# Norm chain on other engines, tables before the first root, 13 + 2 warm-ups, Silu in the last FFN run

## The chip, the cores and the metric

The kernel runs on the 8 NeuronCores of one Trainium2 chip. The 16 sequences are shared out, two to a core; weights go to all cores, and the cores don't talk to each other. The metric is the device time in microseconds of the slowest core. Of each core five engines are named here: TensorE (PE), VectorE (DVE), ScalarE (ACT), GpSimd (POOL) and SyncE (SP, which starts all DMAs of data).

## The reference

x is 16 x 256 x 128, float32. The layer is a "macaron": FFN, attention, FFN, each behind a layer norm without gain.

```python
x = x + 0.5 * ffn(layernorm(x))      # the same FFN weights both times
x = x + attention(layernorm(x))
x = x + 0.5 * ffn(layernorm(x))

layernorm(x) = (x - mean) / sqrt(var + 1e-5)             # over 128 channels
ffn(x): scores = softmax(x @ gate_w); the two largest of 8, divided by their sum -> w
        y = sum_e w[e] * ((silu(x @ w_gate[e]) * (x @ w_up[e])) @ w_down[e])   # e of 8, 128 -> 256 -> 128
        y + (silu(x @ ws_gate) * (x @ ws_up)) @ ws_down                        # the shared expert
attention: 16 query heads and 4 key/value heads of width 8, RMS norm of q and k, a rotary turn,
        v gated by a sigmoid; each head is split in two halves with a causal softmax of their own,
        joined as a1 - lambda a2 and a1 + lambda a2, then @ Wo.T
```

All eight experts are computed for every token and weighed, with weight 0 where an expert was not chosen.

## The kernel before

**Stages.** A core has two sequences (BATCH = 2) of 256 tokens. That gives four FFN runs, numbered 0 to 3 (run f is sequence f % 2; runs 0 and 1 come before attention, 2 and 3 after it), two attentions and six norms, numbered l = 0 to 5: norms 0 and 1 feed FFN runs 0 and 1, norms 2 and 3 the attentions, 4 and 5 runs 2 and 3. An FFN run has nine experts; `c = 9 f + n` counts them through. The shared one comes first in runs 0 to 2 and last in run 3.

**A norm** is a chain over four engines. `stats` and `moments` (VectorE, lines 864 and 871) give mean and variance per token; `lifted` (VectorE, 878 and 879) gives minus the mean and variance plus epsilon; `power` (GpSimd, 642 and 643) raises the latter to -1/2 and multiplies the former by it; `normed` (ScalarE, 717) writes x * rstd - mean * rstd, two activations of 128x128. Then `turn_x` (TensorE, 1196) transposes it into PSUM, `x_hi` (ScalarE, 723) rounds it to the short float format of the fast matmul, and `x_lo` (VectorE, 883) keeps the remainder. Each product of x with weights is three matmuls (lines 1188 to 1190: hi by hi, hi by lo, lo by hi), so weights are split likewise, once: `split_hi` (ScalarE, 700) and `split_lo` (VectorE, 847), for each of the nine experts as its DMA lands.

**The gate.** `logits` on TensorE, then some twenty small VectorE operations (lines 888 to 973; the order of equals needs the table `before`, made by `make_ranks`), a transpose, and `spread` (1225), which needs the table `pick` and lays the weight of each expert out over all rows; `keep_spread` (735) copies it to `w_all`.

**An expert** is `gate_proj` and `up_proj` (six matmuls of 256 columns each, into one bank each), an activation, `hidden` (VectorE, 989, activation times up), `weigh` (VectorE, 998, times the token's weight, not for the shared expert) and `down_proj` (1257, four rows of matmuls in full float32). In runs 0 and 1 the activation is ScalarE's Silu (746), which also frees the gate's bank. In runs 2 and 3 (TANH_RUNS) it is Tanh (744), since Tanh lies in the same function table as the softmax's Exp, and VectorE forms (1 + tanh) * gate in `silu_mul` (980); only this frees the bank: the next `gate_proj` waits for `g_read`. `hidden` has three buffers, so expert c's waits for the down projection of c - 3.

**Fixed fills.** GpSimd makes the identity matrix, fills `qs`, `ks`, `v1` and `kb` with constants (`clear_q`, `clear_v`, `clear_k`), and makes the tables (`make_ranks`: eight small fills, `before` and `pick` in one step). `warm_up(0)` on TensorE is ten matmuls of 128x512 on the identity, `warm_up(1)` five more behind the first `turn_x`.

**What sets the order.** Every engine runs a fixed list of steps in order; semaphores tie them. The lists come from `plan()`, run when the program is built: a greedy simulation in which each step has a duration (PARTS), perhaps an earliest date (`at`, CLEARED, LOADED) and a rank, the length of the way from it to the end plus a constant for its stage (AHEAD) and its kind (PREFER). An engine that is free takes, among the steps that could start within PATIENCE of the earliest, the one of the highest rank; it never idles while something can start. The dates exist in the plan alone: on the chip an engine takes the next step of its list as soon as its semaphores allow. Five PSUM banks are shared out by the same simulation.

Of the kernel before, what the change touches and what calls it, by code (L numbers as in the profile page):

```python
# [65 lines left out]
PREFER = {
    "add_att": 4.8, "add_y": 5.5, "all_odds": -1.7, "balance": -0.8, "below_one": 104, "best_two": 1.1,
    "causal": 8, "choose": -0.1, "clear_k": -21.7, "clear_q": -8.8, "clear_v": -31.1, "combine": -5.7,
    "compare": 1.3, "count": 5, "denominators": -11.5, "down_proj": -125.7, "exp": 7.7, "gate_max": 6.4,
    "gate_proj": -96.4, "gate_tanh": -1.2, "gated_v": -21.7, "guess": -34.8, "hidden": -42.8, "inverse": -16.4,  # L70
    "invert_two": 5.5, "keep_o": -0.4, "keep_qkv": -19.8, "keep_spread": 0.2, "keep_w": -8.3, "less_max": -50.1,
    "lifted": -0.8, "load_table": -6.5, "logits": 0.6, "lower": -0.4, "make_gain": -13.2, "make_ident": 19.4,
    "make_lambda": 20.1, "make_mask": -1.4, "make_ranks": 59.7, "make_rotary": 23.4, "mean_sq": 2.6, "mix": -4,
    "moments": 0.3, "newton": 1.8, "normalise": -23.7, "normed": -73.4, "odds": -0.7, "out_proj": 5.2,
    "place_k": -10.8, "place_q": 11.6, "place_q2": -0.4, "power": 6.8, "project": 0.2, "raise_two": 29.5,
    "rotate": 2, "row_max": -15.7, "scale_heads": 8.9, "score_max": -51.3, "scores": -5.1, "shift": -6.5,
    "shift_hi": -36.3, "silu": 14, "silu_mul": -42, "split_att_hi": 24.1, "split_att_lo": 4.4, "split_gate_hi":
    17, "split_gate_lo": 0.2, "split_hi": 9.7, "split_lo": -64.8, "spread": 5.3, "stack": 6, "stack_hi": -93,
    "stats": -2.3, "sum_two": 13.7, "times_lambda": 13.7, "turn_k": 2.4, "turn_o": -63.6, "turn_q": -155.5,
# [1344 lines left out]
```

## Time and profile before

| | |
|---|---|
| timed runs | 181.25, 181.33, 180.35 us; median 181.25 |
| the profiled execution | 180.73 us; span of the slowest core (core 1) 179.0 us, of the quickest 176.8 |
| TensorE, matmuls | 164.5 us busy (92%), 1079 instructions |
| TensorE, weight loads | 131.0 (73%) |
| VectorE | 135.8 (76%), 427 |
| ScalarE | 94.3 (53%), 192; among them two table loads of 1.28, at 0.81 (Silu) and 77.41 (Exp) |
| GpSimd | 53.3 (30%), 123 |

```profile
PE   6429999999999988989998999999999999999992
DVE  0464879864568996999996999866768989887870
ACT  3246456213942219578789667769845251362210
POOL 7979200000249202086450605725500100000000
```

Each digit is the busy share of one engine in a fortieth of the span, 4.5 us, in tenths; 9 stands for 90% or more. The ends of matmuls are modelled, so a 9 of TensorE may still hide short waits: the distance between the starts of two matmuls tells them. A line of the trace gives start, duration, engine, line of the kernel, operation, what it writes and reads, the shape and how many were merged, and in brackets the idle time of the engine just before it with what ended it.

### The profile page before, as it was taken

Reading aid. Unit: us, or ns where it says so; the run is one execution under the profiler, and the core shown is the slowest. Engines: PE = TensorE matmul, PEld = TensorE weight load, DVE = VectorE, ACT = ScalarE, POOL = GpSimd, SP = SyncE. Lnnn points to the kernel's source line nnn. Section 1 sums busy time; section 2 is a strip of 40 time slices with the busy share of each in tenths; the row PEclk is TensorE's granted clock in tenths of the full one; section 3 lists DMA queues with packets and bytes.
Section 4 is the critical chain, followed back from the end, with each engine's and each line's share of the span. In section 5 each row is a group of like instructions: output and inputs, shape, how many; then the busy total and the mean of one; then the engine's idle time right before and its main releaser. Section 6 shows DMA issues by size and latency. Waiting matters only on the chain.

```text
span 179.0 us, 3368 instructions; the slowest of 8 cores (176.8 to 179.0 us)
## 1 busy us (share of the span) xinstructions
PE 164.5 (92%) x1079; PEld 131.0 (73%) x1079; DVE 135.8 (76%) x427; ACT 94.3 (53%) x192; POOL 53.3 (30%) x123
## 2 busy tenths in 40 slices
PE   6429999999999988989998999999999999999992
PEld 5129898998999965445664577568768998999981
DVE  0464879864568996999996999866768989887870
ACT  3246456213942219578789667769845251362210
POOL 7979200000249202086450605725500100000000
PEclk9999999999999999999999999999999999999998
DMA  4996000000000000000000000000000000010001
GB/s 81 265 305 237 8 0 5 0 0 0 5 0 2 4 2 0 0 0 0 4 0 2 4 0 0 4 2 0 4 0 2 0 4 0 0 29 4 0 0 29
DMA packets 2688, 4.48 MB, mean 25 GB/s; under 512 B 368, under 2 KB 1520, under 8 KB 2672
## 3 DMA queue, kind: packets, MB, share of 16 engines
q1 hardware_dynamic: 2672, 4.27, 8.3%
q8 instruction: 9, 0.15, 0.4%
q14 instruction: 7, 0.06, 0.1%
HBM read 4.01 MB, written 0.26 MB: 24 GB/s over the span
## 4 chain that ended last, share of the span: by engine, by line
PE 50%; ACT 2%; DVE 1%; issue 1%; DVEq 0%; ACTq 0%
PE bank L1257 9%; PE bank L1188 6%; PE bank L1190 5%; PE bank L1189 5%; PE bank L1328 4%; PE bank L1317 4%; PE bank L1343 4%; PE bank L1316 3%; PE bank L1331 2%; PE bank L1357 2%; PE bank L1347 2%; PE bank L1225 1%; ACT kb L769 1%; PE bank L1292 1%; ACT q L777 1%
## 5 line engine op out<-in xcount | busy, mean ns | idle before, releaser
L1188 PE MATMUL bank<-x_hi,w_hi 128*128 128x256 f32 x144 | 47.9, 332 | 0.4 <-ACT act_g L746 0.4
L1189 PE MATMUL bank<-x_hi,w_lo 128*128 128x256 f32 x144 | 41.0, 285 | 0.0
L1190 PE MATMUL bank<-x_lo,w_hi 128*128 128x256 f32 x144 | 41.0, 284 | 0.0
L1257 PE MATMUL bank<-hid,w_raw 128*128 128x256 f32 x144 | 36.7, 380 | 0.2 <-DVE hid L998 0.2
L1092 DVE TENSOR_REDUCE mx<-bank 128x4 f32<-128x512 f32 x48 | 31.0, 683 | 4.3 <-PE bank L1317 4.0
L989 DVE TENSOR_TENSOR hid<-act_g,bank 128x512 f32<-128x512 f32 x36 | 24.6, 683 | 11.1 <-PE bank L1190 8.8
L684 POOL TENSOR_SCALAR_AFFINE_SELECT probs<-probs 128x256 f32<-128x256 f32 (+1 forms) x48 | 22.9, 486 | 26.4 <-ACT probs L794 25.2
L1188 PEld LDWEIGHTS bank<-x_hi,w_hi 128*128 128x128 f32 x144 | 28.0, 194 | 3.6 <-issue 1.3
L1189 PEld LDWEIGHTS bank<-x_hi,w_lo 128*128 128x128 f32 x144 | 28.1, 195 | 0.7
L1190 PEld LDWEIGHTS bank<-x_lo,w_hi 128*128 128x128 f32 x144 | 27.9, 194 | 0.0
L794 ACT ACTIVATE probs<-bank 128x512 f32<-128x512 f32 x48 | 26.4, 604 | 1.9 <-PE bank L1331 1.0
L1257 PEld LDWEIGHTS bank<-hid,w_raw 128*128 128x128 f32 x144 | 24.7, 189 | 3.1 <-DVE hid L998 0.6
L1317 PE MATMUL bank<-kb,q 128*128 128x512 f32 x48 | 23.4, 525 | 0.0
L998 DVE TENSOR_TENSOR hid<-hid,w_all 128x512 f32<-128x512 f32 x32 | 21.9, 686 | 0.6
L744 ACT ACTIVATE act_g<-bank 128x512 f32<-128x512 f32 x18 | 10.8, 602 | 19.0 <-PE bank L1190 18.9
L746 ACT ACTIVATE act_g<-bank 128x512 f32<-128x512 f32 x18 | 10.8, 597 | 18.5 <-PE bank L1190 13.2
L642 POOL TENSOR_TENSOR rstd<-rstd,minus_half 128x2 f32<-128x2 f32 x6 | 4.2, 701 | 50.1 <-DVE rstd L879 50.1
L980 DVE SCALAR_TENSOR_TENSOR act_g<-act_g,bank 128x512 f32<-128x512 f32 x18 | 12.3, 685 | 4.6 <-ACT act_g L744 4.4
L1316 PE MATMUL bank<-mask_b,ident_b 128*128 128x512 bf16 x32 | 12.3, 385 | 1.3 <-ACT kb L769 0.5
L1328 PE MATMUL bank<-q,kb 128*128 128x512 f32 x32 | 12.4, 430 | 0.4 <-ACT q L785 0.3
L1317 PEld LDWEIGHTS bank<-kb,q 128*128 128x128 f32 x48 | 9.3, 193 | 1.3 <-issue 1.1
L735 ACT COPY w_all<-bank 128x512 f32<-128x512 f32 x16 | 8.5, 595 | 3.2 <-PE bank L1225 3.2
(153 smaller groups left out, 251.6 us busy)
## 6 DMA issues: line engine op xcount, KB each, us to landing
w_raw<-in_experts_dram SPq DMA_DIRECT2D x9, 384.0 KB, 9.4
x_sb<-in_x_dram SPq DMA_DIRECT2D x2, 128.0 KB, 4.1
out_dram<-x_sb SPq DMA_DIRECT2D x2, 128.0 KB, 1.9
wa_raw<-in_att_w_dram SPq DMA_DIRECT2D x1, 176.0 KB, 10.1
small<-in_small_dram SPq DMA_DIRECT2D x1, 28.0 KB, 3.1
```

The lines of the kernel that those rows point to most:

```text
L684: g.affine_select(out=v, in_=v, compare_op=ALU.is_ge, fill=0.0, base=0, pattern=pat, channel_multiplier=-1).then_inc(causal_done, 1)
L794: read_bank(s.activation(probs[:, hp % 2, j, :], ps_of("mix", b, u)[:], ACT.Exp, scale=float(HALF) ** -0.5), "mix", b, u)
L989: v.tensor_tensor(hid[:, c % 3, :], act_g[:, c % 2, :], u_ps[:], ALU.mult).then_inc(hid_done, 1)
L998: v.tensor_tensor(hv, hv, wv, ALU.mult).then_inc(weighed_dve, 1)
L1092: read_bank(v.tensor_reduce(mx[:, b, c, half, rep, :], ps_of("scores", b, u)[:].rearrange("p (r k) -> p r k", r=KVH), AX.X, ALU.max), "sco ...
L1188: t_.matmul(o, a_hi, m_hi, start=start, stop=False)
L1189: t_.matmul(o, a_lo, m_hi, start=False, stop=False)
L1190: return t_.matmul(o, a_hi, m_lo, start=False, stop=stop)
L1257: ins = t_.matmul(y_ps[:, 0:SEQ], w_raw[:, e, 2, k], hid[:, c % 3, m], start=n == 0 and h == 0, stop=n == NE - 1 and h == 1)
L1316: t_.matmul(o, ident_b[:], mask_b[:], start=True, stop=False)
L1317: t_.matmul(o, q1[:, half, rep, qt * P:(qt + 1) * P], kb[:, b, half, :, kt * P:(kt + 1) * P], start=not diagonal, stop=True).then_inc(unit ...
L1328: ins = t_.matmul(o[:], kb[:, b, half, j, 0:P], q2[:, half, i0:i0 + 2, :], start=True, stop=True)
```

## The change

Seven things. The diff is cut; constants of the plan that only shift ranks are left out but for some.

1. Epsilon is now added by GpSimd, and `lifted` is gone. `moments` itself signals GpSimd.
2. `normed` goes from ScalarE to VectorE: (x - mean) * rstd, two operations of 128x128 that take the mean and rstd per token.
3. The table `pick` is a step of its own (`make_pick`), tables may start at 0.8 us of the plan instead of 4.0, and the first clear of qs at 9.0 instead of 0.6.
4. Warm-ups are 13 and 2 instead of 10 and 5, with a planned length that follows their number.
5. The last FFN run uses Silu.
6. WEIGH_BY_VECTOR is written out; it is the same list (all but the shared expert).
7. AHEAD, PREFER, PATIENCE, durations and dates of the plan are new, so any step may have another place in its engine's list.

```diff
-TANH_RUNS = (2, 3)
+TANH_RUNS = (2,)
-WARM_UP = (10, 5)
-PATIENCE = 0.09
+WARM_UP = (13, 2)
+WARM_MATMUL = 0.215
+PATIENCE = 0.08
-AHEAD = (-308.7, -464.8, -40.9, -35.1, -24.5, -43.8)      # FFN 0, 1, attention 0, 1, FFN 2, 3
+AHEAD = (-1794.9, -1800.8, 6.8, 8.4, 158.6, 2389.4)
 PREFER = {
-    "down_proj": -125.7, "gate_proj": -96.4, "normed": -73.4, "turn_q": -155.5, "weigh_v": -184.7, "power": 6.8,
+    "down_proj": -177,   "gate_proj": -166.5, "normed": -2.9, "turn_q": -6,     "weigh_v": 5.1,    "power": 28.9,
...
-CLEARED = {"q": (0.6, 20.0), "v": (0.6, 60.0), "k": (20.0, 30.0), "mask": 50.0}
-LOADED = {"x": 5.2, "small": 4.5, "expert": 6.4, "next": 1.75, "att": 21.5}
+CLEARED = {"q": (9.0, 20.0), "v": (0.6, 60.0), "k": (20.0, 30.0), "mask": 50.0}
+LOADED = {"x": 5.0, "small": 4.7, "expert": 6.95, "next": 1.5, "att": 21.5}
...
-    step(G, "make_ranks", at=4.0)
+    step(G, "make_ranks", at=0.8)
+    step(G, "make_pick", at=0.8)
...
-        step(V, "lifted", l, after=[("moments", l)])
-        step(G, "power", l, after=[("lifted", l), ("make_ident",)])
-        step(S, "normed", l, after=[("power", l), ("turn_x", l - 2) if l >= 2 else None])
+        step(G, "power", l, after=[("moments", l), ("make_ident",)])
+        step(V, "normed", l, after=[("power", l), ("turn_x", l - 2) if l >= 2 else None])
...
-        norm(f, [], at=LOADED["x"] + 3 * f)
+        norm(f, [], at=LOADED["x"] + 2.7 * f)
...
 def power(l):                                             # GpSimd
-    self_.done(g.tensor_tensor(rstd[:, p], rstd[:, p], minus_half[:], ALU.pow))
-    g.tensor_tensor(less_mean[:, p], less_mean[:, p], rstd[:, p], ALU.mult).then_inc(rstd_done, 1)
+    self_.done(g.tensor_scalar(rstd[:, p], mv[:, p, :, 1], LN_EPS, None, ALU.add))
+    g.tensor_tensor(rstd[:, p], rstd[:, p], minus_half[:], ALU.pow).then_inc(rstd_done, 1)
...
-def normed(l):                                            # ScalarE
-    act.wait_ge(rstd_done, l + 1)
-        ins = s.activation(xn[:, p, j, :], x_sb[:, b, j, :], ACT.Identity, bias=less_mean[:, p, j:j + 1],
-                           scale=rstd[:, p, j:j + 1])
+def normed(l):                                            # VectorE
+    dve.wait_ge(rstd_done, l + 1)
+        ins = v.tensor_scalar(xn[:, p, j, :], x_sb[:, b, j, :], mv[:, p, j, 0:1], rstd[:, p, j:j + 1],
+                              ALU.subtract, ALU.mult)
```

## Rows read from the trace of the kernel before

**Rows 1.** Two stretches of core 1: window, length, busy time (instructions) of each engine, clock, DMA.

```profile
0.00:15.00 15.00, 7.26 (x18) 5.29 (x19) 5.41 (x19) 6.59 (x13) 12.54 (x37) 1.00 0.81 226
65.00:80.00 15.00, 12.88 (x66) 7.24 (x64) 13.21 (x56) 10.55 (x24) 4.43 (x11) 1.00 0.00 1
```

**Rows 2.** Instructions of core 1 in order of time, the head.

```profile
1.53 1.80 POOL L597 MEMSET qs<- 128x2048 f32 x1
...
1.63 4.63 PE L1184 MATMUL bank<-ident_r 128*128 128x512 f32 x10 [1.63 <-POOL ident_r L571]
...
4.67 0.48 DVE L864 BATCH_NORM_STATS2 st<-x_sb 128x6 f32<-128x128 f32 x2
...
8.68 0.69 POOL L642 TENSOR_TENSOR rstd<-rstd,minus_half 128x2 f32<-128x2 f32 x1
...
9.46 0.20 POOL L643 TENSOR_TENSOR less_mean<-less_mean,rstd 128x2 f32<-128x2 f32 x1
...
10.92 0.62 ACT L700 CAST w_hi<-w_raw 128x512 fp32r<-128x512 f32 x1 [2.65 <-DMA w_raw<-in_experts_dram]
...
11.44 0.88 ACT L717 ACTIVATE xn<-x_sb,less_mean,rstd 128x128 f32<-128x128 f32 x2
...
12.37 0.69 PE L1196 MATMUL bank<-ident_r,xn 128*128 128x128 f32 x2 [6.11 <-ACT xn L717]
...
13.50 0.42 DVE L883 TENSOR_TENSOR x_lo<-bank,x_hi 128x256 fp32r<-128x256 f32 x1
```

**Rows 3.** The same view, TensorE of core 1: products in FFN run 0.

```profile
14.99 0.41 PE L1188 MATMUL bank<-x_hi,w_hi 128*128 128x256 f32 x1
...
29.36 0.28 PE L1188 MATMUL bank<-x_hi,w_hi 128*128 128x256 f32 x1
...
30.05 1.02 PE L1257 MATMUL bank<-hid,w_raw 128*128 128x256 f32 x4
...
32.44 0.47 PE L1188 MATMUL bank<-x_hi,w_hi 128*128 128x256 f32 x1
...
34.72 0.47 PE L1188 MATMUL bank<-x_hi,w_hi 128*128 128x256 f32 x1
```

**Rows 4.** Stretches of core 5, as rows 1.

```profile
0.00:7.00 7.00, 3.93 (x10) 2.86 (x10) 1.66 (x6) 1.79 (x3) 5.97 (x24) 1.00 0.60 125
9.00:12.00 3.00, 0.24 (x1) 0.24 (x2) 2.05 (x8) 1.69 (x4) 2.67 (x7) 0.50 0.98 317
```

**Rows 5.** Instructions of core 5 in order of time, 14 to 29 us.

```profile
14.38 0.41 PE L1188 MATMUL bank<-x_hi,w_hi 128*128 128x256 f32 x1
...
16.56 1.80 POOL L610 MEMSET kb<- 128x2048 f32 x1
...
17.30 1.10 DVE L928 TENSOR_SCALAR th<-th 128x16 f32<-128x16 f32 x1
...
28.24 1.02 PE L1257 MATMUL bank<-hid,w_raw 128*128 128x256 f32 x4
```

**Rows 6.** Instructions of core 1 in order of time, one expert of FFN run 3.

```profile
167.64 0.47 PE L1188 MATMUL bank<-x_hi,w_hi 128*128 128x256 f32 x1
167.79 0.69 DVE L980 SCALAR_TENSOR_TENSOR act_g<-act_g,bank 128x512 f32<-128x512 f32 x1
...
168.53 0.19 PEld L1188 LDWEIGHTS bank<-x_hi,w_hi 128*128 128x128 f32 x1
...
170.01 0.47 PE L1188 MATMUL bank<-x_hi,w_hi 128*128 128x256 f32 x1
```

**Rows 7.** The same view, ScalarE before FFN run 3's first activation.

```profile
153.55 0.60 ACT L744 ACTIVATE act_g<-bank 128x512 f32<-128x512 f32 x1 [3.30 <-PE bank L1190]
```

**Rows 8.** The same view, ScalarE at the norm of attention 1.

```profile
71.87 0.88 ACT L717 ACTIVATE xn<-x_sb,less_mean,rstd 128x128 f32<-128x128 f32 x2
```

**Rows 9.** The same view, VectorE from the last norm to the last run's first weighing.

```profile
140.46 0.48 DVE L864 BATCH_NORM_STATS2 st<-x_sb 128x6 f32<-128x128 f32 x2
...
157.45 0.68 DVE L998 TENSOR_TENSOR hid<-hid,w_all 128x512 f32<-128x512 f32 x1
```

More of the change, by code:

```diff
@@ L71 @@
[L71 to L75, printed above, removed]
@@ new lines @@
+    "gate_tanh": -21, "gated_v": -11.9, "guess": 10.4, "hidden": 27.1, "inverse": -13.8, "invert_two": 1.7,
+    "keep_o": -15.9, "keep_qkv": -1.3, "keep_spread": -22.3, "keep_w": 14.5, "less_max": -3.7, "load_table":
+    -57.5, "logits": 13.3, "lower": -1.7, "make_gain": 18.6, "make_ident": 5.8, "make_lambda": 3.5, "make_mask":
+    -17.9, "make_pick": 19.6, "make_ranks": -5.4, "make_rotary": -9.5, "mean_sq": 14.1, "mix": -0.8, "moments":
+    -2, "newton": 9.8, "normalise": -14.2, "normed": -2.9, "odds": 21.1, "out_proj": 3.3, "place_k": -7.2,
@@ new lines @@
+    "place_q": 11.3, "place_q2": 20.1, "power": 28.9, "project": 10.5, "raise_two": -15.2, "rotate": -20.8,
+    "row_max": 6, "scale_heads": 15.1, "score_max": -19.2, "scores": -2.3, "shift": -14.8, "shift_hi": 3.5,
+    "silu": 0.4, "silu_mul": -26.5, "split_att_hi": 4.4, "split_att_lo": -0.8, "split_gate_hi": -2.4,
+    "split_gate_lo": 11.7, "split_hi": -2.6, "split_lo": -19.8, "spread": 75.4, "stack": 10.1, "stack_hi":
+    -70.7, "stats": -15.3, "sum_two": 0.3, "times_lambda": -4.3, "turn_k": 26.9, "turn_o": 1.7, "turn_q": -6,
@@ L83 @@
+    "turn_q2": 27.4, "turn_w": 6.9, "turn_x": 1.1, "turn_y": 5.8, "turn_ya": 0.2, "up_proj": -1.6, "values":
+    -1.2, "warm_up": -25.9, "weigh_v": 5.1, "weights": 38.2, "weights_hi": 7, "weights_lo": -1.9, "x_hi": 11.2,
+    "x_lo": 17.5, "y_out": -4.6, "ya_hi": 4.2, "ya_lo": -4.2,
 }
@@ L194, in gate @@
         for q in range(E // 2):
-            step(T, "spread", f, q, after=[("keep_w", f)])
+            step(T, "spread", f, q, after=[("keep_w", f), ("make_pick",)])
             step(S, "keep_spread", f, q, after=[("spread", f, q)], frees_bank=("spread", f, q))
@@ L871, in moments @@
                     ins = v.bn_aggr(mv[:, p, j, :], st[:, p, j, :])
-                made["moments", l] = self_.mark(ins)
-            def lifted(l):
-                p = l % 2
-                self_.after(made["moments", l])
-                v.tensor_scalar(less_mean[:, p], mv[:, p, :, 0], -1.0, None, ALU.mult)
-                v.tensor_scalar(rstd[:, p], mv[:, p, :, 1], LN_EPS, None, ALU.add).then_inc(stats_done, 1)
+                ins.then_inc(stats_done, 1)
+            def normed(l):
+                p, b = l % 2, l % BATCH
+                dve.wait_ge(rstd_done, l + 1)
+                if l >= 2:
+                    dve.wait_ge(xT_done, l - 1)
+                for j in range(SUB):
+                    ins = v.tensor_scalar(xn[:, p, j, :], x_sb[:, b, j, :], mv[:, p, j, 0:1], rstd[:, p, j:j + 1],
+                                          ALU.subtract, ALU.mult)
+                ins.then_inc(xn_done, 1)
             def x_low(l):
```

42 lines of the change are left out of this document (17 added, 25 removed), and 9 rows, old and new, of the table PARTS.

## The prediction, made before the changed kernel was run

> **What bounds the kernel now.** The page's first line: the slowest core spans 179.0 us, the quickest 176.8. The time of this execution was 180.73 us, so 1.73 lies outside the span. Next the page's part 2 and two stretches of core 1 [rows 1]: from 15 us on TensorE's row is nearly all nines, with one hole, 2.1 of the 15 us from 65 to 80. In the first 15 us it is busy for 7.3, all of it warm-up and one transpose. So there are two places to win: the 15 us before the first FFN product, and whatever slows a TensorE that shows as busy. The instructions in order of time give both.
>
> In the head [rows 2, 3] the first product of expert weights starts at 14.99. Back from it: it waits for the rounded and remainder halves of the transposed x (remainder 13.50 to 13.92) and for five warm-up matmuls; the transpose starts at 12.37, after ScalarE's normalisation (11.44 to 12.32). GpSimd had rstd and the scaled mean ready at 9.66, but ScalarE stood in front of a copy of weights that were still under way (2.65 idle), and took up `normed` only behind it (10.92 to 11.54). The root itself began at 8.68, although the statistics had ended at 5.15: GpSimd was at the fill of qs (1.80), the fills of ks and v, and the tables.
>
> The clock is the second thing in the head. On core 1 a product of 256 columns takes 0.41 at 14.99 and 0.28 at 29.36 (the first of a group shows more): the lower and the upper of the two levels, 1.2 and 2.4 GHz, though the profile's column says 1.00 there. Core 5 got through its ten first warm-ups in 3.93 us against core 1's 4.63, so it rose within them; it then stood idle, and was granted 0.50 from 9 to 12 [rows 4].
>
> **The change in the head.** (a) The clear of qs goes behind the tables: 1.53 to 3.33 is free, 1.8 us. The ranks' fills and both tables stay ahead of the root, and so does the clear of v, since nothing else of GpSimd is due earlier: its order is greedy and x comes only at 4.67. The root step starts at 8.68 - 1.8 = 6.9. The statistics end at 5.15 and the variance follows a quarter of a microsecond later, without the two operations of `lifted`, so GpSimd waits for nothing. (b) The step now adds epsilon and then takes the power: by the neighbouring small operation 0.20 (bounds 0.1 and 0.3), plus 0.1 between the two, plus 0.69: done at 7.9. (c) `normed` is two VectorE operations of 128x128 in place of ScalarE's 0.88. No such row exists; above, the ScalarE pair's 0.88; below, a single tiny operation at 0.20; nearest, the pair of statistics over the same inputs, 0.48, and a remainder of the same 256 elements, 0.42 [rows 2]. I take 0.48: done at 8.4. VectorE has little else there: the first weight remainder, an operation of 128x512 like those of rows 6 (0.69), may stand behind `normed` and end by 9.2, ahead of need. ScalarE's wait for weights is no longer in this chain. (d) Turn of x at 8.5 against 12.37. TensorE has ended 13 warm-ups by then: 13 x 0.46 from 1.63 is 7.6 at the lower level. (e) Only two warm-ups behind it, 0.9 instead of 2.3 at 0.46 each, so the product waits for the chain instead: 12.37 to 13.92 is 1.55, plus 0.35 of signal and weight load: 8.5 + 1.9 = 10.4. Bounds 9.8 (no 0.48, no add) and 12.4 (ScalarE or VectorE standing before a weight copy). Against 14.99 that is 4.6 earlier.
>
> How much of it arrives? The landmark is the first product of a weighted expert (down projection), at 30.05 on core 1: from there TensorE is never short of work. It lay 15.1 after the first product on core 1, and 13.9 on core 5, where the clock was up early [rows 3, 5]. Thirteen warm-ups, a gap of about 1 us and no long idle after it should leave more cores at the upper level; I take half of that difference, -0.6. Against it: weights are bound to their transfers. The third expert's copy can't start before 10.92 [rows 2], so two more weight remainders of 0.69 now fall between gate logits and landmark, and GpSimd's later fills fall there as well. On core 5 an operation of 16 elements took 1.10, where one of that size takes some 0.2 [rows 2], and ended with the GpSimd fill that ran from 16.56 to 18.36 [rows 5]. I charge 0.8 for both, between 0 and 1.4 + 1.1. Head: 4.6 + 0.6 - 0.8 = 4.4.
>
> A sentence apart on the rule: the Trainium skill, "SBUF — State Buffer", section "Who interferes with whom", says that VectorE's single-input operations in their two-port modes and GpSimd share one port pair, that whichever starts first keeps it for its whole instruction, and that the other is blocked altogether. By that rule the new `normed` can be held for a whole fill; the trace agrees for the 16-element operation above (1.10 instead of 0.2). What it would do here is the first rival.
>
> **The last FFN run.** TensorE looks full there, yet an expert takes 2.37 us (167.64 to 170.01), against 2.28 in the first run (32.44 to 34.72) [rows 3, 6]. Row by row: VectorE's product follows Tanh at 167.79 and ends 168.48, and only then may the next gate projection overwrite the bank; its weight load starts at 168.53, the moment it may, where elsewhere it is drawn ahead, and that is some 0.1 late. With Silu the bank is free before 167.79, 0.7 us early. Nine experts x 0.09 = 0.8 (bounds 0 and, for four sharp rows, 1.1). VectorE loses nine operations of 0.69, 6.2 us, which ends no wait in this stretch. Silu has the same shape as Tanh (0.60 in rows 7). The change adds a table load: 1.28, as the two of before. ScalarE stands idle for 3.30 before the last run's first activation at 153.55 [rows 7]; if that cover were gone, up to 1.3. The tail's end is unchanged: hid of the last expert waits for the up projection, not for the activation.
>
> **The middle.** Four more norms: ScalarE loses 0.88 each, VectorE gains about 0.3, GpSimd nothing. In attention the rows show a place for it: `normed` starts at 71.87 with no idle time before it, so ScalarE came to it from other work [rows 8]. The new order of all steps (AHEAD, PREFER) can't be read from the trace; TensorE's hole from 65 to 80 is 2.1, so it can give about that, and what it can cost is a rival. I set the middle to 0 (bounds -2.1 and the rival's +8).
>
> **Sum.** 180.73 - 4.4 - 0.8 = 175.5. The three timed runs have a median of 181.25 and reach from 180.35 to 181.33, so this execution sits 0.5 below the median and inside their spread; I forecast 175.5 and add nothing for it. Its own range is 173.8 to 177.1: head 3.4 to 5.6, last run 0 to 1.1.
>
> **Rivals.**
> (1) The fill of qs comes between the first and the second root, not behind both. It then starts the moment the first root ends, as `normed` does. For: both are released at the same instant, and the operation of rows 5 was held to the fill's end. Against: the plan's dates put the second root ahead of the fill (x at 7.7, the fill at 9.0). Price 1.8: 177.3.
> (2) The attention ramp fills its holes as well, because attention 1's projection no longer waits its turn on ScalarE, which is also rid of 0.88: all of the 2.1: 173.4. Against: VectorE is busy for 13.2 of these 15 us [rows 1], which a norm on it does not relieve.
> (3) Weights and the gating chain, not x, set the landmark: it moves only as far as core 5's already stood, 28.24. Gain 1.8 + 0.8: 178.1. Against: core 5 itself started at 14.38, so the lag followed the start.
> (4) Slower: the new order lets FFN run 2 run ahead of attention 1, so that its products are gone when the last norm starts. Place: between its statistics at 140.46 and the first weighing of the last run at 157.45, 17 us that run 2 now covers [rows 9]. Uncovered, I estimate half of it as TensorE idle, since the chain is shorter with VectorE free and TensorE has the last run's own first projections: 8. Price 8: 183.5. It decides once more than 5.2 us of cover is lost. For: run 3 is now preferred by thousands of units, run 2 by 150 over attention. Against: the same table pushes gate and down projections back by 166 and 177.
> (5) The change doesn't do what it says: something else of GpSimd is put ahead of the root, or VectorE stands before a late weight. Only the last run's 0.8 is left: 179.9.
>
> **How the numbers follow.** Forecast 0.52; (1) 0.20, (2) 0.11, (3) 0.07, (4) 0.07, (5) 0.03. What a measurement can tell from no change is 0.5%, 0.9 us, so faster is below 180.3. That is all but (4), (5), which sits on the edge, and nothing of the others: faster 0.90, same 0.03, slower 0.07. The range goes to 173.0 below, inside (2), and to 178.5 above, past (3), and leaves out (4), (5) and some edges, 0.15.
>
> **What would show it.** In the profile after: GpSimd's power starting at 7.0 to 7.4 and the turn of x at 8.3 to 8.8; the first FFN product at 10 to 11; the landmark at 25 to 26.5 on the slowest core; 2.28 an expert at the end; a third table load inside idle ScalarE time. Rival (1) shows as a `normed` operation of over 1 us that ends with a fill, (3) as TensorE waiting for VectorE between 12 and 28, (4) as a TensorE hole around 135 to 150. A gain under 3 us, or a head that moves by 4 without the end moving, would prove me wrong.

## The result: 1% slower, and the profile after

The changed kernel took 182.57 us (median of 4 runs, 182.29 to 183.41), the kernel before 180.89 beside it (180.35 to 181.33): a ratio of 1.0098, 95% interval 1.0064 to 1.0133. I had forecast 175.5. The profiled execution took 182.81, with a span of 181.1 on core 4. In some executions, whatever the kernel, the cores of one die run some 10% longer at a lower clock; these, and any that lie more than 1.5% above the fastest of their kernel, are left out of the medians and ratios below.

The page of the changed kernel, its granted clock in 40 slices and its cores:

```profile
PEclk9955997999999997899999999999999999999999
```
```profile
core 3: 178.0 us, clock 0.977
core 4: 181.1 us, clock 0.953
core 7: 177.8 us, clock 0.978
```

Five cores lie at 177.8 to 178.3, cores 0, 4 and 5 at 179.9 to 181.1. The clock row dips outside of the head at slices 7, 16 and 17, counted from 1. The head of core 4, its instructions in order of time (start, length, engine, line, operation, idle time before it and what ended it), answers to [rows 2, 3]:

```profile
6.86 0.23 POOL L647 TENSOR_SCALAR rstd<-mv 128x2 f32<-128x2 f32 x1
7.17 0.72 POOL L648 TENSOR_TENSOR rstd<-rstd,minus_half 128x2 f32<-128x2 f32 x1
7.84 1.80 POOL L602 MEMSET qs<- 128x2048 f32 x1
...
7.93 1.86 DVE L875 TENSOR_SCALAR xn<-x_sb,mv,rstd 128x128 f32<-128x128 f32 x2 [3.54 <-POOL rstd L648]
...
9.85 0.69 PE L1194 MATMUL bank<-ident_r,xn 128*128 128x128 f32 x2 [3.29 <-DVE xn L875]
...
12.82 0.56 PE L1186 MATMUL bank<-x_hi,w_hi 128*128 128x256 f32 x1
```

The root is early, as planned, but the fill of qs and the normalise pair start together and end together: 1.86 instead of the 0.59 that the same pair takes later (22.37). The warm-ups are over at 6.55, TensorE stands idle for 3.29, and the first product comes at 12.82. Windows of core 4, as [rows 4], then two of core 7:

```profile
9.00:12.00 3.00, 1.99 (x7) 1.30 (x7) 2.41 (x7) 1.41 (x3) 0.65 (x1) 0.50 0.99 317
15.00:18.00 3.00, 3.00 (x16) 3.00 (x16) 2.13 (x7) 1.65 (x5) 2.87 (x8) 0.50 0.47 178
...
29.00:32.00 3.00, 3.00 (x9) 2.41 (x8) 2.46 (x6) 0.89 (x3) 0.00 (x0) 0.53 0.00 0
...
70.00:73.00 3.00, 2.95 (x7) 1.64 (x8) 1.92 (x5) 2.69 (x7) 1.72 (x11) 0.52 0.00 0
```
```profile
29.00:32.00 3.00, 3.00 (x21) 2.82 (x20) 2.95 (x9) 0.60 (x1) 0.00 (x0) 1.00 0.00 0
...
70.00:73.00 3.00, 2.63 (x11) 1.10 (x11) 3.00 (x8) 0.71 (x2) 0.00 (x0) 1.00 0.00 0
```

The last figure but two is the granted clock. Core 4 falls to the lower level (0.50, 1.2 GHz) twice in the middle, at 29.2 to 32.6 and 70.1 to 73.5; core 7 does not. So do cores 0 and 5 (both places) and 1 and 2 (the second). The kernel before has no such drop behind 21 us (three of its cores, 1, 3 and 4, have no clock record ahead of 21, where the column reads 1.00; their products take 0.41 until 19 to 20 and 0.28 after), and from y_out(1) to y_out(3) its cores agree within 0.3 us. I therefore read stages on undisturbed cores, those without a drop behind the head, and the drops apart. A stage is read at the start of ScalarE's copy of a run's output (y_out) or, for the landmark, of the first weighted down projection; e2, e9 and e13 are experiments below:

| us | landmark | y_out(0) | y_out(1) | y_out(2) | y_out(3) |
|---|---|---|---|---|---|
| before, core 7 | 28.14 | 41.22 | 63.92 | 152.23 | 173.24 |
| after, core 7 | 27.78 | 43.10 | 63.72 | 153.20 | 174.06 |
| after, core 4 | 28.59 | 45.52 | 66.11 | 156.61 | 177.47 |
| e2, core 0 | 28.11 | 41.19 | 63.90 | 152.17 | 172.71 |
| e13, core 2 | 24.43 | 40.30 | 60.90 | 150.28 | 171.15 |
| e9, core 4 | 24.50 | 40.33 | 60.84 | 150.32 | 170.85 |

Undisturbed, the change moves the landmark by 0.36 and is 0.8 behind at the end: runs 0 and 1 together 0.2 shorter, then 1.0 lost on core 7, and 1.4 on cores 3 and 6, which have no drop either (110.8 from y_out(1) to y_out(3), core 7 110.3, before 109.3). Core 4 loses 3.4 more than core 7: 0.8 before the landmark (clock at 0.50 until 18.9), 1.6 from there to y_out(0) (first drop), 0.8 from y_out(1) to the fourth norm's x_hi (second drop), 0.2 after. The last run, core 7, answers to [rows 6, 7]:

```profile
149.51 1.28 ACT L740 ACT_TABLE_LOAD   x1
150.80 0.60 ACT L740 ACTIVATE act_g<-bank 128x512 f32<-128x512 f32 x1
...
162.81 1.02 PE L1255 MATMUL bank<-hid,w_raw 128*128 128x256 f32 x4
165.11 1.03 PE L1255 MATMUL bank<-hid,w_raw 128*128 128x256 f32 x4
```

2.29 to 2.30 an expert. The table load costs TensorE nothing: it has no gap over 0.07 from 130 to 155.

### The profile page after: what moved, and what is told of

It reads as the page before. It is cut to its first block, busy times and chain, and to the rows that moved or that the text cites. A ratio compares the mean times of both kernels' runs of the same rounds, so it can differ in the third digit from the quotient of the medians.

```text
span 181.1 us, 3349 instructions; the slowest of 8 cores (177.8 to 181.1 us)
## 1 busy us (share of the span) xinstructions
PE 168.1 (93%) x1079; PEld 134.1 (74%) x1079; DVE 133.8 (74%) x418; ACT 90.3 (50%) x181; POOL 53.2 (29%) x123
## 4 chain that ended last, share of the span: by engine, by line
PE 44%; DVE 3%; ACT 2%; issue 1%; POOL 1%; DVEq 0%
PE bank L1255 8%; PE bank L1186 6%; PE bank L1188 5%; PE bank L1187 5%; PE bank L1341 4%; PE bank L1326 3%; PE bank L1315 3%; PE bank L1314 2%; PE bank L1345 2%; PE bank L1329 1%; PE bank L1223 1%; PE bank L1290 1%; PE bank L1355 1%; ACT kb L763 1%; POOL probs L689 1%
## 5 line engine op out<-in xcount | busy, mean ns | idle before, releaser
L1188 PE MATMUL bank<-x_lo,w_hi 128*128 128x256 f32 x144 | 41.7, 289 | 0.0
L1187 PE MATMUL bank<-x_hi,w_lo 128*128 128x256 f32 x144 | 41.6, 289 | 0.0
L1255 PE MATMUL bank<-hid,w_raw 128*128 128x256 f32 x144 | 37.6, 395 | 0.3 <-DVE hid L996 0.3
L689 POOL TENSOR_SCALAR_AFFINE_SELECT probs<-probs 128x256 f32<-128x256 f32 (+1 forms) x48 | 23.7, 503 | 29.1 <-ACT probs L788 27.7
L1255 PEld LDWEIGHTS bank<-hid,w_raw 128*128 128x128 f32 x144 | 26.4, 198 | 3.5 <-DVE hid L996 0.7
L1315 PE MATMUL bank<-kb,q 128*128 128x512 f32 x48 | 24.3, 561 | 0.1
L647 POOL TENSOR_SCALAR rstd<-mv 128x2 f32<-128x2 f32 x6 | 1.5, 248 | 53.3 <-DVE mv L865 53.3
L1314 PE MATMUL bank<-mask_b,ident_b 128*128 128x512 bf16 x32 | 13.1, 410 | 0.4 <-DVE mx L1090 0.3
L1315 PEld LDWEIGHTS bank<-kb,q 128*128 128x128 f32 x48 | 10.0, 209 | 1.6 <-issue 1.3
L978 DVE SCALAR_TENSOR_TENSOR act_g<-act_g,bank 128x512 f32<-128x512 f32 x9 | 6.1, 682 | 3.6 <-ACT act_g L738 3.6
## 6 DMA issues: line engine op xcount, KB each, us to landing
wa_raw<-in_att_w_dram SPq DMA_DIRECT2D x1, 176.0 KB, 11.5
```

Of the source, the lines that this page charges most:

```text
L689: g.affine_select(out=v, in_=v, compare_op=ALU.is_ge, fill=0.0, base=0, pattern=pat, channel_multiplier=-1).then_inc(causal_done, 1)
L1187: t_.matmul(o, a_lo, m_hi, start=False, stop=False)
L1188: return t_.matmul(o, a_hi, m_lo, start=False, stop=stop)
L1255: ins = t_.matmul(y_ps[:, 0:SEQ], w_raw[:, e, 2, k], hid[:, c % 3, m], start=n == 0 and h == 0, stop=n == NE - 1 and h == 1)
L1314: t_.matmul(o, ident_b[:], mask_b[:], start=True, stop=False)
L1315: t_.matmul(o, q1[:, half, rep, qt * P:(qt + 1) * P], kb[:, b, half, :, kt * P:(kt + 1) * P], start=not diagonal, stop=True).then_inc(unit ...
```

## Experiments

Ratios are against the kernel before, run beside. Where I speak of an order held fixed, the steps and banks of the plan were written out, so that nothing else moved.

**e1, e2, e3, e4.** The first four each take one suspect.

```diff
 e1: GpSimd's list of the changed kernel
-power(0) clear_q(0) power(1)
+power(0) power(1) clear_q(0)
 e2: the kernel before, orders held
-TANH_RUNS = (2, 3)          # and the nine silu_mul steps of run 3
+TANH_RUNS = (2,)
 e3: the changed kernel; zeros is a cleared tile
+t_.matmul(y_ps[:, 0:SEQ], zeros[:], x_hi[:, 0, :], start=False, stop=False)   # x3, x2, x2 before down_proj(1), (2), (3)
+t_.matmul(u_ps[:, 0:SEQ], zeros[:], x_hi[:, 0, :], start=True, stop=True)     # x3, x3, x4, x2 in the gaps from 64 to 70
     # e3: 19 such matmuls in all, called keepers below
 e4: the changed kernel's functions
-PLAN, BANK = plan()
+PLAN, BANK = the order and banks of the kernel before; normed where its inputs come, normed(2) behind weigh(10)
```

> The changed kernel with one step moved in GpSimd's list: clear_q(0), the 1.80 us fill of qs, stands behind power(1) instead of between power(0) and power(1). Theory 1 (the fill holds the normalise pair on VectorE): the pair at 7.93 takes 0.60 instead of 1.86, the turn of x starts at 8.5 to 8.7 instead of 9.85, the first FFN product at 11.4 to 11.6 instead of 12.82; the end comes 1.2 earlier if nothing else sets the first run, so 181.4 against 182.6. Theory 2 (the first run is set by the later experts' splits and the weights, not by the first product): the pair shortens just the same, but the first weighted down projection stays within 0.4 of 28.6 and the time within 0.4 of 182.6. Theory 3 (the granted clock takes it): with the warm-ups' burst ending 2 instead of 3.3 us before the first product the clock stays up through the first products, and the gain is 1.5 to 2.5, 180.1 to 181.1.

Measured: 181.19 (180.55 to 182.72), ratio 1.0028 [0.9991, 1.0065]. Core 5, then core 3:

```profile
7.93 0.60 DVE L878 TENSOR_SCALAR xn<-x_sb,mv,rstd 128x128 f32<-128x128 f32 x2 [1.86 <-POOL rstd L651]
...
10.70 0.53 PE L1189 MATMUL bank<-x_hi,w_hi 128*128 128x256 f32 x1
```
```profile
17.30 1.81 POOL L605 MEMSET qs<- 128x2048 f32 x1
...
18.16 2.83 DVE L878 TENSOR_SCALAR xn<-x_sb,mv,rstd 128x128 f32<-128x128 f32 x2
19.05 1.80 POOL L618 MEMSET kb<- 128x2048 f32 x1
```

Theory 1 holds for its mechanism (pair 0.60, first product 10.7 to 11.6, landmark 26.6 to 27.5 and 28.3 on core 3, 1.4 gained), but the fill, moved into a row of four, now holds the second pair: 0.76 to 2.83 over the cores, and through two fills on core 3. Four cores still drop their clock. It is not theory 3: from 10 to 15 the granted clock was still 0.50 to 0.66 on seven cores.

> The kernel before, with all its orders kept, but the last FFN run uses Silu in place of Tanh and the product on VectorE (nine products less; one more table load). Theory 1 (the chain gate product, activation, hidden, weighing, down sets the cadence of 2.37 per expert in the last run and loses one VectorE operation): 2.28 per expert, 0.1 to 0.8 earlier, 180.1 to 180.8 against 180.9. Theory 2 (the last run is bound by TensorE and VectorE's time is spare): no change within 0.2. Theory 3 (the table load, 1.28 us, falls where ScalarE is awaited): slower by 0.3 to 1.2.

Measured: 180.41, ratio 0.9968 [0.9942, 0.9994]. Core 7 of before, then core 0 of e2, down projections of the last run:

```profile
162.41 1.02 PE L1257 MATMUL bank<-hid,w_raw 128*128 128x256 f32 x4
164.78 1.02 PE L1257 MATMUL bank<-hid,w_raw 128*128 128x256 f32 x4
```
```profile
162.26 1.02 PE L1260 MATMUL bank<-hid,w_raw 128*128 128x256 f32 x4
164.50 1.02 PE L1260 MATMUL bank<-hid,w_raw 128*128 128x256 f32 x4
```

Theory 1: 2.37 becomes 2.24, and the end comes 0.5 earlier at an equal landmark (173.24 to 172.71). Silu is a gain of 0.3%.

> The changed kernel with 19 extra matmuls that add nothing to any value (zero weights, 256 columns, some 0.11 us each at 2.4 GHz): 3 ahead of the second down projection and 2 ahead of each of the next two (where the granted clock fell to 0.50 at 28 to 32.7 on cores 0, 4, 5), and 3, 3, 4 and 2 in the gaps of TensorE from 64 to 70. Theory 1 (the drops of the clock in the middle, each at 0.50 for 3.4 us, are what sets cores 0, 1, 4 and 5 behind cores 3, 6 and 7, and TensorE's gaps ahead of them bring them on): no core drops between 20 and 175, all spans lie within 0.6 of 178.5, and the time is 180.6 to 181.2 against 182.6. Theory 2 (the drops come whatever TensorE does, for a cause outside of the program): as many drops as in the changed kernel, and the time 182.8 to 183.4, the extra matmuls' own 0.5 on top. Theory 3 (the spread among cores is there without the drops): no drops, but spans still 1.5 to 3 apart.

Measured: four runs between 180.33 and 199.8, which give no ratio. The profiled one (184.05) shows no drop behind 60 us on any core (five cores in the changed kernel), and two cores with one at 20 to 33. Six spans lie within 177.7 to 178.5. So filled gaps keep the clock up at 65 to 74 (theory 1), and the keepers at 28 did not settle the first place. Core 3 showed why its own came, GpSimd, VectorE and TensorE:

```profile
15.91 1.81 POOL L619 MEMSET kb<- 128x2048 f32 x1
17.66 1.81 POOL L606 MEMSET qs<- 128x2048 f32 x1
19.41 1.81 POOL L619 MEMSET kb<- 128x2048 f32 x1
...
16.94 4.30 DVE L931 TENSOR_SCALAR th<-th 128x16 f32<-128x16 f32 x1
...
22.39 0.39 PE L1200 MATMUL bank<-x_hi,w_hi 128*128 128x256 f32 x1 [3.24 <-DVE hid L992]
```

A 16-element operation of the gate, `below_one` (0.17 when free), is held through three fills in a row: it does not get in between two of them. TensorE runs dry for 3.24, and its clock falls. On the other seven cores the same instruction took 0.82.

> The changed kernel's instructions (norm chain on VectorE, tables ahead, 13 warm-up matmuls and 2, Silu in the last run, clear_q(0) between the two roots as in the changed kernel), but in the order and the banks of the kernel before; only the norm steps stand where their inputs come. Theory 1 (of the loss, about 1 us undisturbed and the two drops of the clock belong to the replanned order of the middle): first product near 12.8 as in the changed kernel, first weighted down projection 27.5 to 28.3, no drops after 21 us, and 178.5 to 180.0. Theory 2 (what costs is the norm chain itself, the normalise pair on a busy VectorE in the middle): the middle from the second to the fourth y_out is still 110.3 instead of 109.3, and the time is 181.5 to 182.6. Theory 3 (the old order has nothing to gain from an earlier head, because the landmark is set by the weights): landmark within 0.3 of 28.1 to 28.6 and 180.5 to 181.

Measured: 185.44, ratio 1.0246 [1.0168, 1.0325], worse than any theory. VectorE's below_one was held for 1.08 to 3.99, the clock stayed at 0.50 up to 20 to 27 us, and the landmark came at 30.2 to 33.4, although the first product came at 11.2 to 11.5. Held steps, the low clock and the place of normed(2) are mixed in this run; e6, e10 and e12 take them apart.

**e5 to e8.** Norm chain alone, fills paced, a longer warm-up, and the two orders joined.

```diff
 e5: e2 with, for l = 2 to 5, the changed kernel's moments, power and normed (normed(2) behind weigh(10))
 e6: the changed kernel
-power(0) clear_q(0) power(1) ... clear_k(0) clear_q(1) clear_k(1)
+power(0) power(1) ... wait hid_done 6, clear_q(0), wait 7, clear_k(0), wait 8, clear_q(1), wait 9, clear_k(1)
 e7: e6
-WARM_UP = (13, 2)
+WARM_UP = (22, 6)
 e8: e6's orders up to y_out(1), from there those of before with Silu and its norm chain (l = 3 to 5); WARM_UP = (22, 6), orders held
```

> e2 (the kernel before with Silu in the last run, all orders and banks kept) with one thing more: from the third norm on (l = 2 to 5) the norm chain is the changed kernel's, two steps on GpSimd behind the moments and the normalise pair on VectorE instead of ScalarE; the head stays that of before. Theory 1 (the norm chain itself costs in the middle, since VectorE is the tighter engine there): from the second to the fourth y_out 109.6 to 110 us instead of e2's 108.8, and 181.3 to 181.7 against e2's 180.5. Theory 2 (the middle of e4_old_order was longer for its disturbed head, not for the norm chain): 108.8 and 180.5 again, within 0.2. Theory 3 (my prediction's, the shorter chain is worth something where a norm is awaited): 108.2 to 108.6.

Measured: 182.70, ratio 1.0091 [1.0061, 1.012]: 2.3 above e2. But y_out(1) to y_out(3) took only 109.3 to 109.6 (e2 108.8); the rest was lost ahead of it, on the third norm. e5 on core 2, then e10 (below) on core 6:

```profile
44.44 0.72 POOL L759 TENSOR_TENSOR rstd<-rstd,minus_half 128x2 f32<-128x2 f32 x1
...
47.37 0.60 DVE L1005 TENSOR_SCALAR xn<-x_sb,mv,rstd 128x128 f32<-128x128 f32 x2
```
```profile
44.30 0.72 POOL L759 TENSOR_TENSOR rstd<-rstd,minus_half 128x2 f32<-128x2 f32 x1
...
45.06 0.60 DVE L1005 TENSOR_SCALAR xn<-x_sb,mv,rstd 128x128 f32<-128x128 f32 x2 [1.16 <-POOL rstd L759]
```

The pair stood in VectorE's list behind two steps that wait themselves: a place that I had chosen, in e4 too. None of the theories had that.

> The changed kernel with the four 1.80 us fills of qs and kb taken out from between and behind the first two roots and done one at a time, each behind a hidden product of the first run (the 6th to the 9th, some 30 to 40 us), so that GpSimd holds nothing from 9 to 28 us. Theory 1 (VectorE's small TENSOR_SCALAR steps, below_one at 17 and the normalise pair at 20, are held by the row of fills, 0.8 us mostly and up to 4.30, which starves TensorE and brings clock drops at 20 to 33): below_one and both normalise pairs at 0.17 and 0.60 on all cores, the first weighted down projection at 25.8 to 26.6, no drop from 20 to 35 us on any core, and 180.0 to 180.6 against 182.6 for the changed kernel and 181.2 for e1_fill_late. Theory 2 (the holds cost nothing beyond the first pair, as e1_fill_late's did): as e1_fill_late, 181.2. Theory 3 (moved fills hold VectorE in the middle of the first run instead): the first run ends 0.5 to 1.5 later than e1's, 181.7 to 182.7.

Measured: 180.77 (179.75 to 181.67), ratio 0.9993 [0.9969, 1.0017]. Core 4:

```profile
15.06 0.17 DVE L931 TENSOR_SCALAR th<-th 128x16 f32<-128x16 f32 x1
...
25.61 2.64 PE L1260 MATMUL bank<-hid,w_raw 128*128 128x256 f32 x11 [0.27 <-DVE hid L1001]
```

Theory 1 for the holds: gone on all cores, and the landmark at 25.3 to 26.6. But core 7 still drops at 25, and four cores at 65, and the median is 0.2 above the expected band.

> e6_paced with 22 and 6 warm-up matmuls instead of 13 and 2, so that TensorE is busy from 1.6 to about 8.5 and again between the turn of x and the first product. Theory 1 (the granted clock falls to 0.50 at about 9 because TensorE stands idle from 6.55 to 9, and the first products then take double): no slice at 0.50 between 9 and 16, the products of the first expert at 0.11 to 0.12 us each instead of 0.21, first weighted down projection 1 to 1.5 earlier than e6's, and 178.8 to 179.6. Theory 2 (the first run waits for the experts' splits, not for TensorE): the clock stays up and the first weighted down projection moves by less than 0.4. Theory 3 (the longer burst delays the turn of x or the first product): the first product later than 10.9.

Measured: 183.49, ratio 1.0122 [1.0084, 1.0161]. The clock stayed up as expected (no slice at 0.50 before 24), yet the landmark came at 27.0 to 27.8 and all eight cores dropped at 25 to 33. This run changed two things: the planner reads WARM_UP as a duration, so the order was replanned, with the weights' steps later (w_parts done at 24.5 on core 5, at 20.3 in e8). It can't tell what the warm-ups alone are worth; e8 can, with the orders held.

> e7_paced_warm up to the second y_out; from there the order of the kernel before, with its norm chain (normalise pair on ScalarE) for the last three norms, and Silu in the last run. Theory 1 (the replanned middle costs 1 us of its own and the norm chain on VectorE up to 1): from the second to the fourth y_out 108.8 as in e2 instead of 110.3, so 1.5 below e7_paced_warm, 177.3 to 178.1. Theory 2 (the middle is set by what the head hands over, not by its order): within 0.4 of e7_paced_warm. Theory 3 (drops of the clock at 65 to 74 remain and set the slowest core): spans 1.5 to 3 apart, and a gain under 1.

Measured: 178.16 (177.9 to 178.41), ratio 0.984 [0.9811, 0.9869]. The landmark is at 24.5 to 25.2, so the clock kept up through the head is worth about 0.9 over e6. From y_out(1) to y_out(3) it takes 109.7 to 110.4, not e2's 108.8: the replanned run 1 is shorter (20.5 against 22.7) but leaves more of attention 0 to do (x_hi(3) 8.3 behind it instead of 7.5). Most of the 5.3 gained on e7 is the head's (landmark 2.5 earlier) and the first drop, which now comes on three cores, at 25 and 36, instead of eight; theory 1 had only the middle. Seven cores drop at 65, core 5 here:

```profile
63.00:66.00 3.00, 2.08 (x19) 1.73 (x19) 2.57 (x20) 1.66 (x5) 0.24 (x1) 0.98 0.01 3
66.00:69.00 3.00, 3.00 (x11) 1.78 (x11) 1.41 (x3) 2.96 (x8) 0.66 (x2) 0.50 0.00 0
```

**e9 to e12.**

```diff
 e9: e8 with keepers as in e3: x3 before down_proj(1), x6 before turn_w(1), x4 before turn_y(1), x4 before turn_k(0, 0), x4 before turn_q(0, 3), x3 before scores(0, 0)
 e10: e5, VectorE's list
-hidden(10) weigh(10) normed(2)
+normed(2) hidden(10) weigh(10)
 e11: e8's orders, but the head as changed: WARM_UP = (13, 2), clear_q(0) between the roots, fills not paced
 e12: e2, orders held but for the head
+make_pick, short make_ranks, power(0), power(1), clear_v(0); fills paced as in e6; normed(0) ahead of split_hi(0), x_hi(0) behind it; x_lo(0) ahead of stats(1); WARM_UP = (13, 2)
```

> e8_merged with 24 matmuls of 256 columns with zero weights, which add nothing to any value: 3 ahead of the first weighted down projection, 6 ahead of the second turn of the weights (TensorE idle for 0.77 there in e8), and 4, 4, 4 and 3 in TensorE's gaps from 61 to 67. Theory 1 (the drops of the granted clock to 0.50, on 7 of 8 cores at 65 and on cores 1, 5, 6 at 25 to 39, come behind TensorE's gaps, and each costs 0.3 to 1.5): no core drops between 16 and 170, and 177.0 to 177.7 against 178.2. Theory 2 (drops are not brought on by gaps): as many as in e8, 178.2 to 178.8. Theory 3 (the keepers themselves stand on the path): no drops but no gain either, 178.0 to 178.6.

Measured: 176.69 (176.24 to 177.96), ratio 0.9782 [0.9732, 0.9833]: 2.2% faster than before, the best of all. All cores of the profiled execution between 174.1 (core 5, mean clock 0.997) and 174.8 (core 7, 0.999):

```profile
PEclk9999999999999999999999999999999999999999
```
```profile
11.28 0.28 PE L1330 MATMUL bank<-x_hi,w_hi 128*128 128x256 f32 x1
...
24.50 1.67 PE L1399 MATMUL bank<-hid,w_raw 128*128 128x256 f32 x7
```

Theory 1, 0.3 below its band. The head's products take 0.28 (0.41 at the lower level), and 24 matmuls that compute nothing are worth 1.5 us by the medians, 1.1 by the ratios. The slowest execution (177.96) has one core at a mean clock of 0.990 and a span of 176.2; one drop takes 0.01 off the mean (e6, core 1: 0.990 with one stretch at 0.50, 10.6 to 14.0), so a drop still came there.

> e5_norm_alone with one step moved in VectorE's list: the normalise pair of the third norm stands ahead of hidden(10) instead of behind weigh(10). Theory 1 (of e5's 2.5 us, about 1.5 was that place in VectorE's queue: root ready at 45.1, pair at 47.4): x_hi of the third norm 1.4 us earlier than e5's relative to the first y_out, and 181.0 to 181.7 against e5's 183.0 and e2's 180.5. Theory 2 (VectorE's time is what counts wherever the pair stands): hidden(10) is pushed back by 0.6 and the time stays at 182.4 to 183.0. Theory 3 (the norm chain's shorter way is then worth something): 180.0 to 180.5.

Measured: 180.81, ratio 0.999 [0.9967, 1.0013]. Nearest to theory 1, 0.2 below its band: of e5's 2.3 us, 1.9 were the place in the queue. The chain on VectorE itself costs 0.4, and by the stages 0.6: from y_out(1) to y_out(3) 109.4 on core 6 instead of e2's 108.8, 0.4 of it from the fourth norm's x_hi on (101.8 instead of 101.4).

> The changed kernel with its head as it is (fill between the roots, 13 and 2 warm-ups) and its orders up to the second y_out; from there the order and the norm chain of the kernel before, with Silu in the last run. Theory 1 (the replanned middle is 1.5 us longer than the old one with Silu, whatever the head): 108.8 from the second to the fourth y_out instead of 110.3, and 180.8 to 181.3 against 182.6. Theory 2 (e8's gain came from its head alone): 182.3 to 182.8. Theory 3 (the drops of the clock at 65 to 74 take the gain on most cores): 181.3 to 182.2.

Measured: seven executions from 180.95 to 183.62, median 182.88, ratio 1.0068 [1.0027, 1.0109], and three more at 184.36 to 185.11: little or nothing gained on the changed kernel, so theory 2 or 3, which the ratio can't tell apart. Seven of eight cores dropped at 27 to 35, and on core 4 below_one was held for 4.31. Only core 7 was undisturbed: y_out(3) at 173.46 against 174.06, so 0.6, not 1.5. The replanned middle is a small part of the loss; the time of both kernels is set by the disturbed cores.

> e2 (before with Silu in the last run) with an earlier head in the old order: make_pick and a short make_ranks ahead of the first root and the fills behind hidden(5) to hidden(8), one at a time, 13 and 2 warm-ups, the first normalise pair (still on ScalarE) ahead of the first split, x_hi(0) behind it; the norm chain of before throughout. Theory 1 (my prediction's: what comes out of an earlier first product is an earlier landmark, the old order included): first product at 10.5 to 11.5, first weighted down projection 25.5 to 26.5 instead of 28.1 to 30, and 177.8 to 179 against 180.5. Theory 2 (the old order holds the first activation behind the split of the sixth expert, which lands late, so TensorE starves and the clock stays at 0.50): first product as early, but the landmark within 0.7 of 28.5 and the time 180 to 181.5. Theory 3 (worse: starved for longer, as in e4_old_order): 182 or more.

Measured: 180.05 (179.48 to 180.9), ratio 0.9949 [0.9927, 0.9971]. ScalarE and TensorE of core 4:

```profile
13.82 1.64 ACT L816 CAST w_hi<-w_raw 128x512 fp32r<-128x512 f32 x3
15.37 0.59 ACT L861 ACTIVATE act_g<-bank 128x512 f32<-128x512 f32 x1
...
9.53 0.38 PE L1316 MATMUL bank<-x_hi,w_hi 128*128 128x256 f32 x1 [0.67 <-DVE x_lo L1011]
...
16.10 0.55 PE L1316 MATMUL bank<-x_hi,w_hi 128*128 128x256 f32 x1 [4.25 <-ACT act_g L861]
```

The first product is 5 us earlier than before, the landmark not at all (28.15; 28.14 on core 7 of before): theory 2. TensorE waits 4.25 for the first activation, which stands behind the weights' copies in ScalarE's list, and its clock is at 0.50 from 13.8 to 20.7. So in the old order an early first product is worth next to nothing: 0.2% against e2.

**e13, e14.**

```diff
 e13: the changed kernel's own orders, with e6's paced fills, WARM_UP = (22, 6) with orders held, e9's keepers
 e14: e12
-split_hi(2) normed(1) split_hi(3) split_hi(4) split_hi(5) silu(0) split_hi(6) gate_tanh(0) silu(1)
+split_hi(2) silu(0) normed(1) split_hi(3) split_hi(4) silu(1) split_hi(5) split_hi(6) gate_tanh(0)     # and on VectorE gate_max(0), less_max(0), hidden(0), hidden(1) earlier
```

> The changed kernel in its own orders and banks, with all repairs of e9: the four fills behind hidden(5) to hidden(8), 22 and 6 warm-ups with the orders held fixed, and e9's 24 keepers. It differs from e9 only behind the second y_out: there the changed kernel's order and its norm chain on VectorE. Theory 1 (fills and clock were most of the loss; the replanned middle with its norm chain costs 0.6 to 0.8 undisturbed): no drops from 16 to 170, 110.3 from the second to the fourth y_out against e9's 109.7, and 177.2 to 177.9 against e9's 176.7 and 182.6 for the changed kernel. Theory 2 (the changed kernel's middle is slower by itself by 2 or more): 178.7 or above. Theory 3 (the order does not matter behind the second y_out): within 0.3 of e9.

Measured: 178.39 (177.04 to 179.46), ratio 0.9854 [0.9801, 0.9907]. In the profiled execution (177.04) no drop on any core, spans 174.7 to 175.3, landmark 24.4 to 25.0, y_out(1) to y_out(3) 110.2 to 110.7. The median is above theory 1's band and the profiled execution below it: in the two slowest (179.46 and 178.82) four cores and one core have a mean clock of 0.99, so a drop each, and the longest spans. Without drops the spans say some 0.6 behind e9. So with fills and clock mended, the changed kernel is 4.2 faster than it was and 1.5% faster than before.

> e12_head_old_order with the first two activations moved up on ScalarE (silu(0) from behind the split of the sixth expert to behind that of the third, silu(1) to behind that of the fifth) and their partners on VectorE (the gate's maximum, hidden(0), hidden(1)) likewise. Theory 1 (in the old order the landmark was held by the activation's place in ScalarE's list, which left TensorE idle for 4.25 and its clock at 0.50 from 14 to 20): second expert's products at 12 to 13 instead of 16.1, landmark 25.5 to 27 instead of 28.2 to 29.4, and 177.8 to 179.2 against 180.05. Theory 2 (the landmark goes by the weights' way through the gate and the splits of all nine experts, whatever the activations do): landmark within 0.5 of 28.2, 179.6 to 180.4.

Measured: 178.75 for the profiled run, the other three 181.8 to 182.7; no ratio. Landmark at 27.6 to 28.7, so theory 2. VectorE and TensorE of core 0:

```profile
18.17 0.28 DVE L1029 TENSOR_TENSOR ge<-lsub 128x128 f32<-128x128 f32 x1
...
23.36 0.29 PE L1343 MATMUL bank<-ident_r,w_parts 128*16 128x128 f32 x2 [0.90 <-DVE w_parts L1101]
```

The logits' maximum was subtracted at 10.90, but the gate's comparison stands in VectorE's list behind the remainder of the sixth expert's weights (17.57 to 18.25). In the changed order it starts at 13.42 (11.45 in e8). TensorE's last wait ahead of the landmark is now for the gate's weights (0.90 at 23.36), where in e12 it was for an activation (at 18.50). That the gate chain's place is what holds the landmark once the activations are early is read from these rows; I did not move it by itself.

## Why the prediction was wrong

From the slowest core of before (core 1) to the slowest of after (core 4), the landmark moved from 30.05 to 28.59 and not to 25.65, y_out(1) from 65.81 to 66.11, and the span from 179.0 to 181.1 and not to 173.8. So 2.9 of the missing 7.3 us lie before the landmark, 1.8 between it and y_out(1), and 2.6 behind. (By its own terms the sum's range would be 174.0 to 177.3; that changes nothing here.)

- **The head's start** (steps c and e, first product at 10.4), the first step that failed. The root came as said (6.86, done at 7.89), the pair costs 0.60 when free and not 0.48. It was held to 1.86: rival 1, chance 0.20, whose place and cause were right. I had weighed against it that the plan's dates put the second root first; but VectorE's list has the second sequence's statistics behind the first pair (mean and variance ready at 13.33), so GpSimd's list has the fill first. First product 12.82; without the hold 10.7 to 11.6 (e1).
- **What arrives of it** (+0.6 for the clock, -0.8 for locks and splits), the second. These windows go from the first product to the landmark: after on core 7, e13 on core 2, before on core 7, e12 on core 4. Behind the length comes TensorE's busy time; the last figure but two is the clock.

```profile
12.82:27.78 14.96, 14.54 (x95) 13.33 (x96) 12.21 (x40) 9.19 (x20) 7.56 (x12) 0.88 0.29 95
10.84:24.43 13.59, 13.34 (x99) 12.15 (x99) 11.97 (x41) 9.10 (x19) 2.23 (x9) 1.00 0.42 138
14.30:28.14 13.84, 12.27 (x96) 11.50 (x94) 11.73 (x39) 8.53 (x18) 3.99 (x3) 0.99 0.17 60
9.53:28.15 18.62, 14.01 (x94) 13.11 (x95) 14.03 (x48) 11.51 (x24) 4.62 (x13) 0.82 0.41 134
```

In the changed order TensorE is hardly idle there (0.4 and 0.3 us), so its clock sets the stretch. The +0.6 did not come: behind the warm-ups TensorE idled for 2.3 to 3.3, not for about 1, and all eight cores were back at 0.50 until 15.8 to 18.9. Kept up (e8 against e6), the clock is worth 0.9. The locks were mis-sized: 0.65 for below_one on an undisturbed core, up to 4.3 with a drop of the clock behind it; with the fills out of the way the landmark came at 25.3 to 26.6 (e6), and with the clock kept up as well at 24.4 to 25.0 (e13), on core 2 3.7 earlier than on core 7 of before for a first product 3.5 earlier. So in this order the landmark does follow the first product, and the fills and the clock had taken the gain; in the old order it doesn't (e12: 5 us and nothing). Rival 3 (weights and gating set the landmark, 0.07) had nearly the right landmark, 28.24, but not the cause: e13 has the same weights and the same gating order. Cores 1 and 5 of before, from which I had drawn the lag [rows 3, 5], differed by 0.6 in their start and by 1.2 in the lag, and their clocks differed too: core 1's products were slow until 20, core 5 was back at full clock at 14.8.

- **The clock drops at 28 and 70**, which no step had: on core 4 1.6 in FFN run 0 and 0.8 in the attention ramp. The undisturbed cores span 177.8 to 178.1, less than the 179.0 of the slowest core of before, so "slower" came true by the drops; e3's one steady execution, 180.33, points the same way.
- **The middle at 0.** Undisturbed 1.0 to 1.4 longer from y_out(1) to y_out(3), although Silu gives 0.5 back there: against e2's 108.8 it is 1.5 to 2.0. The old order and chain behind y_out(1) give 0.4 to 0.9 of it back (e11: 109.9 for 110.3 to 110.8), 0.4 to 0.6 of which is the norm chain by itself (e10); the other 1.1 is what the replanned run 1 leaves to do. Rivals 2 and 4 did not come.
- **The last run, 0.8.** Right in mechanism, but 0.5 alone (e2): only four experts went at 2.37, the first ones and the last already took 1.56; the row that I had read is one of the four [rows 6]. In the changed kernel y_out(2) to y_out(3) is only 0.15 shorter (20.86 for 21.01, core 7).

The Trainium skill, "SBUF — State Buffer", section "Who interferes with whom", has the loser of the shared port pair blocked for the winner's whole instruction; the traces agree (1.86 for 0.60, to the end of the fill). With fills in a row they show the hold going on: 2.83 through two, 4.30 and 4.31 through three.

Open is why the undisturbed cores fall into two groups (110.3 and 110.8), and why some cores drop at 28 and others do not, with the same instructions at nearly the same times. The rows show one thing: in after, e1 and e11 all eleven cores that came back from the head's low clock at 17.1 or later dropped again at 27 to 31, and the twelve that were back by 16.9 did not (core 3 of e1 fell for the first time at 23). Whether the unsteady executions of e3 and e14 are the long hold of below_one or something else is open as well.

## What to carry to other kernels

An earlier first instruction is worth what the stretch behind it passes on: in one run move the start alone and look whether the first point of full work moves, and if it doesn't, look for what holds it (a place in a list, a held step, the clock). Keep long GpSimd fills out of stretches in which VectorE has small TENSOR_SCALAR steps, and never in a row; tie each to a semaphore that comes later. When cores of one program differ, look at their granted clock by window before reading any order as slow, and try matmuls that add zero in TensorE's gaps.

## What was not expected of the hardware

Short gaps of TensorE in a stretch that is otherwise full went ahead of falls of the granted clock from 1.00 to 0.50: 0.26 at 28.3 and three of 0.43 to 0.48 from 66 to 69 on core 4 of after, 0.77 at 32.9 on core 1 of e8, which fell at 36. They are not the whole cause: cores 3 and 7 of after had the same gaps and kept the clock, and before has gaps of 0.47 and 0.49 at 64 to 67 and never fell there. 24 matmuls of 256 columns in these gaps ended the falls on every core of the profiled executions (e9, e13), and in the other three executions of each by the mean clock on all but one core of 24 (e9) and five of 24 (e13). The Trainium skill, "TensorE: Matmul & The Clock Gate", section "A second HAM failure mode: psum-queue depth-cycling", tells of a kernel whose TensorE idles for short moments between groups of matmuls and whose clock goes down and up for it; these runs agree. A drop cost 0.2 to 0.8 us in the attention ramp, where VectorE and ScalarE share the work, and 1.5 to 1.7 in FFN run 0, where TensorE is the bound.
